# A routed block of experts: expert and tile numbers read into registers two pairs at a time instead of once per turn of eight

**Profile.** How to read it: one execution, slowest core, us unless ns; L and a number is a source line. 1 busy time by engine, 2 the same in 40 slices (tenths; PEclk the granted TensorE clock), 3 DMA queues, 4 the chain that set the end, 5 groups by cost and what they waited for, 6 DMA issues and landing times.

```text
span 459.8 us, 7847 instructions
## 1 busy us (share of the span) xinstructions
PE 381.8 (83%) x2244; PEld 298.9 (65%) x2245; DVE 303.5 (66%) x825; ACT 199.6 (43%) x586; POOL 185.2 (40%) x202
## 2 busy tenths in 40 slices
PE   5986999999999608877999999876899999999900
PEld 5676788887787507343568657745788887777700
DVE  5489466668777568987116506589566767777747
ACT  2305466665554115447423433224366665454321
POOL 4027655513666426460002000125755531666634
PEclk9987799999999957998899999988599999999965
DMA  7973395551222282000000100010222210222295
GB/s 256 404 282 117 99 295 198 168 170 39 87 80 91 84 262 90 1 1 0 0 0 1 46 0 1 1 47 1 80 83 80 80 46 13 91 80 90 87 286 179
DMA packets 25562, 46.14 MB, mean 100 GB/s; under 512 B 3648, under 2 KB 16064, under 8 KB 25536
## 3 DMA queue, kind: packets, MB, share of 16 engines
q1 hardware_dynamic: 19392, 29.03, 18.8%
q0 software_dynamic: 6144, 16.79, 11.1%
HBM read 34.27 MB, written 11.53 MB: 100 GB/s over the span
## 4 chain that ended last, share of the span: by engine, by line
PE 64%; DVE 17%; DMA 6%; issue 4%; POOL 4%; ACT 3%; SPq 0%; DVEq 0%; POOLq 0%; ACTq 0%
PE bank L538 25%; PE bank L552 12%; PE bank L653 6%; PE bank L660 5%; DVE x_tok L1173 4%; PE bank L547 4%; PE bank L522 3%; PE bank L632 3%; DMA arena<-y_rows 3%; POOL arena L372 3%; DVE arena L996 2%; DVE arena L1197 2%; DVE bn L951 2%; PE bank L434 2%; DMA arena<-n_rows,x_row 1%
## 5 line engine op out<-in xcount | busy, mean ns | idle before, releaser
L538 PE MATMUL bank<-w_gu,arena 128*128 x504 | 133.2, 387 | 0.0
L538 PEld LDWEIGHTS bank<-w_gu,arena 128*128 128x128 f32 x504 | 87.4, 194 | 11.7 <-ACT arena L784 0.8
L389 POOL DMA_INDIRECT y_rows<-arena,y_row x64 | 62.5, 976 | 62.4 <-DVE arena L1131 59.7
L381 POOL DMA_INDIRECT arena<-n_rows,x_row x64 | 62.2, 973 | 44.5 <-PE bank L522 37.9
L1111 DVE TENSOR_SCALAR arena<-bank 128x256 f32<-128x256 f32 x126 | 53.5, 424 | 38.6 <-PE bank L538 36.4
L1131 DVE SCALAR_TENSOR_TENSOR arena<-arena,again,bank 128x256 f32 x126 | 60.5, 480 | 25.4 <-PE bank L552 24.1
L552 PE MATMUL bank<-w_d,arena 128*128 x252 | 75.4, 381 | 0.7 <-ACT arena L788 0.7
L792 ACT ACTIVATE arena<-arena 128x128 f32<-128x128 f32 x126 | 39.0, 309 | 75.4 <-DVE arena L1111 75.2
L434 PE MATMUL bank<-upper,ones 128*128 128x128 bf16 x506 | 37.7, 244 | 20.3 <-DVE var_eps L1191 15.4
L362 POOL TENSOR_TENSOR rstd<-var_eps,neg_half 128x4 f32<-128x4 f32 (+1 forms) x11 | 11.6, 1061 | 105.2 <-DVE var_eps L964 92.1
L552 PEld LDWEIGHTS bank<-w_d,arena 128*128 128x128 f32 x252 | 47.4, 190 | 8.5 <-ACT arena L788 2.2
(11 more groups left out here) (154 smaller groups left out, 479.2 us busy)
## 6 DMA issues: line engine op xcount, KB each, us to landing
w_gu<-in_wgu SPq DMA_DIRECT2D x16, 512.0 KB
arena<-y_rows SPq DMA_DIRECT2D x16, 512.0 KB, 5.9
w_d<-in_wd SPq DMA_DIRECT2D x16, 256.0 KB
n_rows<-n_tok SPq DMA_DIRECT2D x4, 512.0 KB, 5.8
w_sq<-in_wsq SPq DMA_DIRECT2D x5, 256.0 KB, 2.7
x_tok<-in_x SPq DMA_DIRECT2D x2, 512.0 KB, 4.1
arena<-n_rows,x_row POOLq DMA_INDIRECT x64, 2.8
w_key<-in_wkey SPq DMA_DIRECT2D x2, 512.0 KB, 3.7
```

What stands on the lines that cost most here:

```text
L381: nc.gpsimd.indirect_dma_start(out=xs[:, s % XRING, :], out_offset=None, in_=n_dram, in_offset=bass.IndirectOffsetOnAxis(ap=x_row[:, s:s + ...
L389: nc.gpsimd.indirect_dma_start(out=y_dram, out_offset=bass.IndirectOffsetOnAxis(ap=y_row[:, s:s + 1], axis=0), in_=y_all[:, s, :], in_offs ...
L538: mm = pe.matmul(bank[2 + u][:, 0:2 * I], xsT[:, u, k, :], w_gu[:, bass.ds(e, 1), k, :], start=(k == 0), stop=(k == KD - 1))
```

**Starting point.**

- time, median of 3 runs: 463.73 us (463.28 to 464.73)
- profiled execution's span: 459.8 us, 7847 instructions
- busy: PE, DVE, ACT, POOL: 381.8, 303.5, 199.6, 185.2 us
- chain that ended last: PE 64%, DVE 17%, DMA 6%, issue 4%, POOL 4%, ACT 3%
- of it, gate and up L538, down L552, turning L547: 25%, 12%, 4%
- DVE L1131 (add the output) x126: 60.5 us busy, 25.4 us idle before it
- DVE L1117 (gate) x126: 43.6 us busy, 3.8 us idle before it
- ACT L792 (silu) x126: 39.0 us busy, 75.4 us idle before it

**Computes.**

```python
logits = flat @ router_w.T                       # 1024 x 32 experts
scores = sqrt(softplus(logits))
_, idx = top_k(scores + expert_bias, 4)
topv = take_along_axis(scores, idx); topv = topv / (topv.sum(-1) + 1e-20)
def body(acc, (wg, wu, wd, p)):                  # for each of the 32 experts
    g = clip(flat @ wg.T, -7, 7)                 # 256 -> 128
    u = clip(flat @ wu.T, -7, 7)
    return acc + p * ((silu(g) * u) @ wd.T)      # 128 -> 256
out = scan(body) + the same with one shared expert
x = x + 0.5 * out
```

**Change tried.** On each of the three engines the list of numbers that was read at the head of a turn is read in pieces, one ahead of every second pair. TensorE reads four numbers per piece (12 at a head before; 8 for the four peeled pairs), ScalarE two (8 before), VectorE two (12 before). Per turn TensorE reads 16 numbers instead of 12, ScalarE 8 as before, VectorE 8 instead of 12.

```diff
@@ TensorE
                 def pairs(at, count, turn):
-                    e = experts_of(at, count + 4)
                     for v in range(count):
+                        if v % 2 == 0:
+                            e = experts_of(at + v + 2, 4)
                         turn_hid(at + v, v % 2)
                         if turn is not None:
                             turn_x(v, v % XRING, turn + 16 * (v // XRING))
-                        gate_up(at + (v + 2), v % 2, e[4 + v])
-                        down(at + v, v % 2, e[2 + v])
+                        gate_up(at + (v + 2), v % 2, e[2 + v % 2])
+                        down(at + v, v % 2, e[v % 2])
@@ ScalarE
                 def pairs(at, count, keep):
-                    t = tiles_of(at + 4, count)
                     for v in range(count):
+                        if v % 2 == 0:
+                            t = tiles_of(at + v + 4, 2)
                         copy_hid(at + v, v % 2)
                         if keep:
                             keep_x(at + (v + 4), v % 2)
-                        copy_x(at + (f * ST + v + 4) if keep else ST * (f + 1), (v + 1) % 2, t[v])
+                        copy_x(at + (f * ST + v + 4) if keep else ST * (f + 1), (v + 1) % 2, t[v % 2])
                         silu(at + (v + 2), v % 2)
@@ VectorE
                 def pairs(at, count, first=False):
-                    t = tiles_of(at, count + 4)
                     for v in range(count):
+                        if v % 2 == 0:
+                            t = tiles_of(at + v + 1, 2)
                         clip(at + (v + 2), v % 2)
-                        add_y(at + v, v % 2, t[1 + v], first and v == 0)
+                        add_y(at + v, v % 2, t[v % 2], first and v == 0)
                         gate(at + (v + 2), v % 2)
```

**Predicted.** TensorE's matmuls were taken to set the pace, with holes at the turn heads. 463.7 us less 5.5 (heads) and 0.4 (VectorE), plus 3 (stops), gave 460.8 us; predicted 461.0 us, 80% range 457.0 to 467.5.

**Outcome.** Change in run time: +3.4%.

The changed kernel takes 478.56 us (478.19 to 479.28, 4 runs) where the kernel before took 463.75 us: a ratio of 1.034, 95% interval 1.0311 to 1.0369 (the quotient of the two medians is 1.032). It is slower by 14.8 us, against a forecast of 461.0 us and a range that ended at 467.5 us.

The account below looks back on a forecast made before the run.

Parts of the forecast that it names:

- TensorE's matmuls set the pace: Pair loops: the chain of waits is TensorE's matmuls, 0.87 us gate and up, 0.43 us down, a transpose between.
- the holes stand at the heads: Turn heads: 0.94 us behind the loop's branch, 0.41 us at the second loop's entry, 0.25 us ahead of the last pairs.
- 0.04 us a number: TensorE's lists at heads: each number costs 0.04 us or a little more, estimated from holes of 0.41 and 0.25 us.
- 14 heads give back about 5.5 us: Seven loop heads per macaron half: TensorE's cut from twelve numbers to four saves 0.3 to 0.5 us a head.
- The branch's part of the hole stays: Heads behind the loop's branch: the part of the hole due to the branch remains; no size given.
- VectorE would be less late at the second loop's entry: Before L1111, VectorE idles 1.09 us; ten numbers fewer take away some 0.2 us, twice.
- a stop mostly fits beside the down projection: TensorE's 44 new stops of four numbers: 0.16 us each mostly fits beside 0.43 us; 0.07 us allowed each, 3 us.
- VectorE and ScalarE would load inside their idle time: Each pair: their two numbers a stop were set against idle times of about 0.20 us (VectorE) and 0.60 us (ScalarE).
- a fixed latency per stop: Each of 44 stops costs about 0.25 us, 11 us against 6 us saved: 469 us; slower overall given 0.29.

**Why the prediction was wrong.**

The main cause: the time of a load into registers goes less by the count of its numbers than by how its list is cut, and the pieces, read ahead of pairs 0, 2, 4 and 6 of a turn (counted 0 to 7), were cut so that half of TensorE's pieces of four numbers and all of the other engines' pieces of two took as long as if each number were read by itself. A list of TensorE's that starts at a multiple of four numbers took 0.33 us for four, 0.59 us for eight and 0.85 us for twelve, some 0.26 us per group of four; four numbers that start two off took 1.0 us, about 0.25 us each. ScalarE's and VectorE's two numbers took 0.49 and 0.52 to 0.77 us, where eight took ScalarE 0.55 us and twelve VectorE 0.85 us. With each group or single number as one read (an estimate from these lengths, as the reads themselves are not recorded), a turn went from 3 to 10 reads on TensorE, from 2 to 8 on ScalarE and from 3 to 8 on VectorE. With TensorE's table moved by two places, the long and the short loads changed places, 1.0 us at pairs 2 and 6 and 0.33 us at pairs 0 and 4. With TensorE's pieces alone the kernel took 473.05 us beside 462.97 us; with the same pieces widened to eight numbers from the multiple of four below, 463.19 us. So nearly all of TensorE's loss, 9.9 us of 10.1 us, came from where the lists start. ScalarE's and VectorE's pieces alone took 470.61 us beside 461.71 us; that these are dear for the same reason is argued from the lengths of their loads, as no run read them in whole groups of four.

The Trainium skill, page "Runtime: NRT & Kernel Launch", section "Instruction fetch mechanics", says that TENSOR_LOAD takes about 200 ns per register even in bulk; it speaks of loads from device memory (HBM), while these tables lie in SBUF. The trace is near that figure where the numbers of a list cost most, at 0.25 us each, and far from it for a list that starts at a multiple of four, at 0.85 us for twelve or 0.07 us a number; for these lists the measurement decides.

Point by point:

- That TensorE's matmuls set the pace and that the holes stand at the heads was right: the chain before shows 0.77 to 0.94 us behind the second loop's branch and 0.55 to 0.63 us behind the first's, and the added holes lengthened the run.
- "0.04 us a number", from holes of 0.41 us behind twelve numbers and 0.25 us behind eight, was the step that failed first. It took a hole for the load: a hole is only what sticks out beyond the 0.43 us of the running down projection, and the two loads behind these holes were 0.85 and 0.79 us long. The profile before had the lengths of the loads themselves, 0.34 us for four, 0.59 us for eight and 0.85 us for twelve, in the rows found under the table's name; the sum should have been made from those, and even they hold only lists that start at a multiple of four. For TensorE's pieces the sum had 5.5 us saved and 3 us added; alone they cost 10.1 us.
- "14 heads give back about 5.5 us": they gave nothing. With four numbers a head of the second loop still shows 0.92 us, since its list starts two off and takes 1.0 us against 0.85 to 1.08 us for twelve. In the first loop the heads grew from 0.55 to 0.63 us to 0.73 and 0.76 us. With eight from the multiple of four below, the heads did shrink, to 0.55 to 0.62 us in the second loop, but there VectorE's list of twelve, left at the head, came out behind them: a down projection took 0.64 instead of 0.43 us.
- "The branch's part of the hole stays": there was little of it. With the table moved by two places the head's list is a short load of 0.33 us, and the heads behind the branch show 0.15 us or no hole at all.
- That VectorE would be less late at the second loop's entry with its shorter list, by 0.2 us twice, held: the clip's wait there fell from 1.09 to 0.90 us, and the down projection that it delayed takes 0.43 us instead of 0.65 us in the first layer and 0.55 us in the second. The size is in part luck: ten numbers at the prediction's own 0.04 us would be 0.4 us, and with TensorE's pieces alone, whose hole there is longer too, that down projection already fell to 0.50 us in the first layer.
- That a stop mostly fits beside the down projection, at 0.07 us each, was right for the stops at pairs 2 and 6, whose load of 0.33 us leaves the pace at 1.41 us on TensorE, and wrong at pair 4, where 1.0 to 1.15 us leave a hole of 0.58 us, and behind it 0.28 us more (the transpose 0.32 instead of 0.11 us, the gate and up 0.94 instead of 0.87 us).
- That VectorE and ScalarE would load inside their idle time failed too. The idle 0.20 and 0.60 us of a pair are not where the loads stand: ScalarE's 0.49 us lies between a silu and the copy that the next down projection needs, VectorE's 0.62 us ahead of its clip, and either makes a down projection wait some 0.27 us. With TensorE's list back at the head, these two alone made 470.61 us against 461.71 us: 8.9 us lost where the sum had 0.4 us gained. With ScalarE's list alone put back the time stayed at 478.57 us, as VectorE's load then held the next pair by as much.
- The sum of the parts, 10.1 and 8.9 us, is over the 14.8 us of the whole change. In the profiled executions the gap is smaller: from the first to the last transpose of each layer (53.2 to 154.0 us in the first layer before, not to 143 us) the two layers together grew from 201.2 us by 10.2 us with TensorE's pieces alone, by 8.1 us with the other two engines' alone and by 16.3 us with all. The 2.0 us left fit the late down projection at pair 4, 0.27 us in each of eight turns: with all pieces in, the chain has TensorE's hole there and the down projection at its 0.43 us. The rest lies in the kernel before, whose median was 461.71 to 463.75 us in the three comparisons.
- The way to the other side that the prediction named, a fixed latency per stop and 469 us, had the direction and not the mechanism: lists of four took 0.33 or 1.0 us by their start alone, and eight numbers that started at a multiple of four were quicker (0.59 us) than four that did not.

**What to carry to other kernels.**

When a list of numbers is read into an engine's registers, start it at a multiple of four numbers of the table and read whole groups of four, even if half of them are not used: TensorE's list, split so, cost no time that can be measured (463.19 us beside 462.97 us), and four numbers of a whole group took 0.33 us where two took 0.49 us or more. For ScalarE's and VectorE's lists this was not tried. Before costing such loads, ask the profile for the rows of the table that they read: their lengths are recorded, while the hole behind them shows only what sticks out. An idle share per pair says little of such a wait: what counts is which instruction stands behind the load and who waits for it.

**What was not expected of the hardware.**

- Four numbers that start two off a multiple of four take three times as long as four that start on one (1.01 against 0.33 us), and in the first loop longer than eight or twelve (0.59 and 0.85 us). Only a start two numbers off was tried, so which boundary counts below that, and starts one or three off, stay open.
- The shortest load seen was 0.31 us, one of ScalarE's lists of four ahead of the loops. The Trainium skill, page "DMA: Bandwidth & Descriptors", section "Latency and other measured facts", gives about 600 ns as the floor of `tensor_load`; the loads recorded here as TENSOR_LOAD go below it, and the measurement decides.
- The same load was at times longer in the second loop than in the first: VectorE's two numbers 0.52 us there and up to 0.77 us here, TensorE's four numbers off a multiple of four 1.01 us there and up to 1.24 us with its pieces alone. What they meet there was not tried. The first load of each engine in an execution was longer too: TensorE's first four numbers 0.52 us in the first layer and 0.34 us in the second.
